# Attention and expert layer: ctx times wo one step ahead, with the loads, norms and banks to match

## What was changed

ctx_wo(0) is made ahead of inverse(0), and ctx_wo(b + 1) inside step b; value_wo is cut in two, and the transposes of the mixing matrix become a function of their own that writes to bank 3 (bank 6 in the last step). In steps 1 and 2 prefix comes behind ctx_wo(b + 1), in the last step behind attend. x of batches 2 and 3 and ctx of batches 2 and 3 are loaded ahead of the first store of x1; the statistics, the rsqrt and the norms of x 2 and x 3 are made a step earlier, as is the fold of ctx 3, now behind the rsqrt of x1 of batch 0. In the last step attend comes ahead of prefix.

```diff
@@ -215,6 +215,9 @@
         def log_bank(b):
             return LOGL if b == B - 1 else LOG
 
+        def mix_bank(b):
+            return INV if b == B - 1 else QEV
+
         s_cst, s_wqk, s_wvo, s_wr, s_b1, s_b2, s_w1 = [sem(n) for n in
             ("rest_of_constants_in", "wq_wk_in", "wv_wo_in", "wr_br_in", "b1_in", "b2_in", "w1_in")]
         s_fwd = sem("forward_transform_in")
@@ -312,6 +315,7 @@
             sp.dma_start(br_s[:, :], br.partition_broadcast(P)).then_inc(s_wr, 16)
             load_residual(0)
             load_residual(1)
+            load_x(2)
             sp.wait_ge(s_blank, 2)
             for k in range(SPARE):
                 a = E * REGION + k * TS
@@ -328,10 +332,10 @@
                 n = len(slots(t))
                 sp.dma_start(xg[:, r, 0:n, :], rows[bass.ds(a, n * P), :].rearrange("(s p) c -> p s c", p=P)).then_inc(s_xg[r], 16)
 
+            load_x(3)
+            load_ctx(2)
+            load_ctx(3)
             for b in range(B - 1):
-                if b + 2 < B:
-                    load_x(b + 2)
-                    load_ctx(b + 2)
                 x1_out(b)
                 if b + 2 < B:
                     load_residual(b + 2)
@@ -432,15 +436,17 @@
             nc.gpsimd.memset(sofar[:, 0, :], 0.0).then_inc(s_blank, 1)
             pool.wait_ge(s_cst, 16)
             cross_spectrum(0)
+            rsqrt(2, mv, vare, rstd, nmr, s_mv, s_rstd, s_xn)
             for b in range(B):
                 if b + 1 < B:
                     cross_spectrum(b + 1)
+                if b == 0:
+                    rsqrt(3, mv, vare, rstd, nmr, s_mv, s_rstd, s_xn)
                 if b + 2 < B:
-                    rsqrt(b + 2, mv, vare, rstd, nmr, s_mv, s_rstd, s_xn)
-                    if b + 2 != 2:
-                        fold_ctx(b + 2)
                     load_w1(b + 2)
                 rsqrt(b, mv2, vare2, rstd2, nmr2, s_mv2, s_rstd2, s_xhat)
+                if b == 0:
+                    fold_ctx(3)
                 if b:
                     scatter(b - 1)
 
@@ -555,7 +561,7 @@
 
             def copy_mix(b):
                 act.wait_ge(s_mt, b + 1)
-                nc_act(mixt[:, :, :], ps[:, INV, 0:D], ACT.Copy).then_inc(s_mtc, 1)
+                nc_act(mixt[:, :, :], ps[:, mix_bank(b), 0:D], ACT.Copy).then_inc(s_mtc, 1)
 
             def norm_x1(b):
                 if b >= 2:
@@ -639,15 +645,16 @@
             front(1, 1)
             act.wait_ge(s_b1x, 1)
             nc_act(b1t[:, :, :], ps[:, INV + 1, 0:E * HC], ACT.Copy).then_inc(s_b1t, 1)
+            copy_ctx_wo(0)
             evens_copy(0)
             exp_top(0)
+            norm_x(2)
             for b in range(B):
                 if b + 1 < B:
                     copy_k(b + 1)
                 if b == B - 1:
                     copy_xhat(b - 1)
                     split_w2(4 * b)
-                    copy_ctx_wo(b)
                     act.wait_ge(s_w1, 16 * E)
                     act.wait_ge(s_table, 1)
                     act.wait_ge(s_kq, 4 * B)
@@ -662,14 +669,14 @@
                     nc_act(gam[:, :], b1t[:, :, :], ACT.Gelu).then_inc(s_gam, 1)
                     act.wait_ge(s_gam, 1)
                     nc_act(gamhi[:, :], gam[:, :], ACT.Copy).then_inc(s_gamhi, 1)
-                if b < B - 1:
-                    copy_ctx_wo(b)
-                split_w2(4 * b + 1)
                 copy_value_wo(b, (0,))
                 copy_mix(b)
                 copy_value_wo(b, (1,))
-                if b + 2 < B:
-                    norm_x(b + 2)
+                if b + 1 < B:
+                    copy_ctx_wo(b + 1)
+                split_w2(4 * b + 1)
+                if b == 0:
+                    norm_x(3)
                 split_w2(4 * b + 2)
                 if b:
                     exp_gap(b - 1)
@@ -1102,6 +1109,7 @@
             stats_x(1)
             fold_x(1)
             products(0)
+            stats_x(2)
             dve.wait_ge(s_blank, 2)
             dve.wait_ge(s_wr, 32)
             dve.wait_ge(s_cst, 16)
@@ -1112,8 +1120,8 @@
                 if b == B - 1:
                     first_table()
                 split_w2(4 * b)
-                if b + 2 < B:
-                    stats_x(b + 2)
+                if b == 0:
+                    stats_x(3)
                 if b:
                     choose(b - 1)
                 if b == 0:
@@ -1234,9 +1242,8 @@
 
             def inverse(b, cs_=range(DC)):
                 pe.wait_ge(s_cross, 2 * b + 2)
-                if b:
-                    pe.wait_ge(s_mtc, b)
                 for c in cs_:
+                    pe.wait_ge(s_cwoc, 2 * b + c + 1)
                     w = slice(c * P, (c + 1) * P)
                     for eo, (g0, g1) in enumerate((("G_RE", "G_IE"), ("G_RO", "G_IO"))):
                         dst = ps[:, INV + c, eo * TS:(eo + 1) * TS]
@@ -1244,10 +1251,13 @@
                         last = mm(dst, cross[:, eo, 1, w], const(g1), start=False, stop=True)
                     last.then_inc(s_inv, 1)
 
-            def ctx_wo(b):
-
-                pe.wait_ge(s_corr, 2 * b + 2)
-                for c in range(DC):
+            def ctx_wo(b, cs_=range(DC)):
+
+                if b:
+                    pe.wait_ge(s_corr, 2 * b)
+                for c in cs_:
+                    if b == 0 and c == 1:
+                        pe.wait_ge(s_b1t, 1)
                     for half in range(2):
                         for k in range(2):
                             last = mm(ps[:, INV + c, half * D:(half + 1) * D],
@@ -1255,21 +1265,27 @@
                                       start=(k == 0), stop=(k == 1))
                     last.then_inc(s_cwo, 1)
 
-            def value_wo(b):
+            def transpose_mix(b):
 
                 if b + 1 < B:
-                    pe.wait_ge(s_prod, 2 * b + 4)
-                for c in range(DC):
-                    if c == 1:
-                        pe.wait_ge(s_mix, b + 1)
-                        for k in range(DC):
-                            last = nc.tensor.transpose(ps[:, INV, k * P:(k + 1) * P], mix[:, k, :], ident)
-                        last.then_inc(s_mt, 1)
-                    for d in range(DC):
-                        pe.wait_ge(s_cwoc, 2 * b + d + 1)
-                        last = mm(ps[:, ATT + c, :], wv_s[:, d, c * P:(c + 1) * P],
-                                  cwo[:, d, :, :].rearrange("p a n -> p (a n)"), start=(d == 0), stop=(d == DC - 1))
-                    last.then_inc(s_vwo, 1)
+                    pe.wait_ge(s_prod, 2 * b + 3)
+                pe.wait_ge(s_mix, b + 1)
+                for k in range(DC):
+                    last = nc.tensor.transpose(ps[:, mix_bank(b), k * P:(k + 1) * P], mix[:, k, :], ident)
+                last.then_inc(s_mt, 1)
+
+            def value_wo(b, c):
+
+                if b + 1 < B:
+                    if c == 0:
+                        pe.wait_ge(s_kev, 2 * b + 4)
+                    else:
+                        pe.wait_ge(s_prod, 2 * b + 4)
+                for d in range(DC):
+                    pe.wait_ge(s_cwoc, 2 * b + d + 1)
+                    last = mm(ps[:, ATT + c, :], wv_s[:, d, c * P:(c + 1) * P],
+                              cwo[:, d, :, :].rearrange("p a n -> p (a n)"), start=(d == 0), stop=(d == DC - 1))
+                last.then_inc(s_vwo, 1)
 
             def attend(b):
 
@@ -1284,7 +1300,7 @@
                 pe.wait_ge(s_xhat, b + 1)
                 if b == B - 1:
                     pe.wait_ge(s_x1, B)
-                    pe.wait_ge(s_cwoc, 2 * B)
+                    pe.wait_ge(s_corr, 2 * B)
                 for c in range(DC):
                     bank = ps[:, XH[c], :] if b == B - 1 else take_bank(use_of["xhat", b, c])
                     for i in range(NI):
@@ -1321,7 +1337,7 @@
                 if e < 2:
                     pe.wait_ge(s_prod, 2 * B)
                 else:
-                    pe.wait_ge(s_mtc, B)
+                    pe.wait_ge(s_corr, 2 * B)
                 dst = ps[:, CB[e // 2], (e % 2) * D:(e % 2 + 1) * D]
                 for h in hs_:
                     j = e * HC + h
@@ -1342,10 +1358,9 @@
             pe.wait_ge(s_cst, 16)
             pe.wait_ge(s_b1, 16)
             nc.tensor.transpose(ps[:, INV + 1, 0:E * HC], b1rows[:, :], const("IDENT", E * HC)[:, 0:E * HC]).then_inc(s_b1x, 1)
-            inverse(0, (0,))
-            pe.wait_ge(s_b1t, 1)
-            inverse(0, (1,))
             pe.wait_ge(s_wvo, 32)
+            ctx_wo(0)
+            inverse(0)
             pe.wait_ge(s_wr, 32)
             for b in range(B):
                 if b + 1 < B:
@@ -1355,13 +1370,23 @@
                     unmoved(1)
                 if b:
                     transpose_xhat(b - 1)
-                ctx_wo(b)
+                value_wo(b, 0)
                 if b:
                     logits(b - 1)
-                value_wo(b)
-                if b:
+                else:
+                    ctx_wo(1, (0,))
+                transpose_mix(b)
```

(11 more changed lines are left out.)

## The computation

```python
def attention(queries, keys, values, wq, wk, wv, wo):      # 16 heads of 16
    Q, K, V = heads(queries @ wq), heads(keys @ wk), heads(values @ wv)
    corr = irfft(rfft(Q) * conj(rfft(K)), n=512)           # over the tokens
    top_vals, top_idx = top_k(corr, 6)
    w = softmax(top_vals)
    out = sum(w[i] * roll(V, top_idx[i] % 16) for i in range(6))   # within a head
    return out @ wo

def experts(x, w1, b1, w2, b2, wr, br):
    topk_vals, topk_idx = top_k(x @ wr + br, 2)
    gates = softmax(topk_vals)
    y = gelu(x @ w1[e] + b1[e]) @ w2[e] + b2[e]            # every expert e
    c = gelu(b1) @ w2 + b2                                 # a row per expert
    return sum(gates * (y[topk_idx] - c[topk_idx] + c.sum(0)))

x = x + attention(layernorm(x), ctx, ctx, wq, wk, wv, wo)
x = x + experts(layernorm(x), w1, b1, w2, b2, wr, br)
```

## Baseline

| | before |
|---|---|
| median of 3 runs | 364.92 us (364.73 to 365.32) |
| the profiled execution's own time | 365.66 us |
| its span | 363.6 us |
| TensorE busy | 343.1 us (94%) |
| VectorE busy | 252.2 us (69%) |
| ScalarE busy | 217.3 us (60%) |
| GpSimd busy | 169.0 us (46%) |
| granted TensorE clock, mean | 0.99 |

### Profiler output for the unedited kernel

One profiled execution on the slowest core, in us unless ns is written; L12 is line 12 of the kernel. 1 busy time (PEld: TensorE's weight loads), 2 busy tenths in 40 slices (PEclk: granted clock), 3 DMA queues, 4 the chain that ended last, 5 costly groups with the idle time before them and its releaser, 6 DMA issues.

```text
span 363.6 us, 8196 instructions
## 1 busy us (share of the span) xinstructions
PE 343.1 (94%) x2463; PEld 319.5 (88%) x2464; DVE 252.2 (69%) x657; ACT 217.3 (60%) x438; POOL 169.0 (46%) x216
## 2 busy tenths in 40 slices
PE   7899999999989989999989999999999999999970
PEld 7798778778869689999988999999999999999960
DVE  4565788869799868979966665666656665567850
ACT  1432557456425557999387678667866686655450
POOL 3490611655817327178665424532454235424751
PEclk9999999999999999999999999999999999999996
DMA  8963354443523463173253233312331233112210
GB/s 279 387 202 108 102 188 163 130 131 153 183 86 111 136 194 105 47 206 61 47 119 60 16 58 58 48 16 50 58 53 16 42 44 41 30 17 31 29 14 0
DMA packets 25820, 34.70 MB, mean 95 GB/s; under 512 B 2976, under 2 KB 22336, under 8 KB 25792
## 3 DMA queue, kind: packets, MB, share of 16 engines
q0 software_dynamic: 7664, 12.67, 17.3%
q1 hardware_dynamic: 13776, 17.48, 15.2%
q10 hardware_dynamic: 4352, 4.20, 3.9%
HBM read 22.17 MB, written 12.56 MB: 96 GB/s over the span
## 4 chain that ended last, share of the span: by engine, by line
PE 76%; DMA 6%; DVE 5%; POOL 4%; issue 4%; ACT 1%; SPq 1%; DVEq 0%; ACTq 0%; POOLq 0%
PE banks L1421 8%; PE banks L1402 8%; PE banks L1420 8%; PE banks L1422 8%; PE banks L1403 8%; PE banks L1404 8%; PE banks L1230 8%; PE banks L1205 3%; PE banks L1253 3%; PE banks L1378 2%; PE banks L1399 2%; PE banks L1400 2%; DMA row_shift<-in_L_ffn_b 2%; POOL rows_by_expert L418 1%; DMA ctx_ring<-in_ctx 1%
## 5 line engine op out<-in xcount | busy, mean ns | idle before, releaser
L1420 PE MATMUL banks<-w2hi,hidden_hi 128*128 x280 | 78.9, 282 | 0.5 <-DVE hidden_lo L992 0.3
L1421 PE MATMUL banks<-w2lo,hidden_hi 128*128 x280 | 79.1, 283 | 0.0
L1422 PE MATMUL banks<-w2hi,hidden_lo 128*128 x280 | 79.1, 282 | 0.0
L1402 PE MATMUL banks<-xhat_hi,w1hi 128*128 128x256 f32 x256 | 73.8, 288 | 2.2 <-DVE rank L858 1.3
L992 DVE TENSOR_TENSOR hidden_lo<-hidden,hidden_hi 128x512 fp32r<-128x512 f32 (+1 forms) x76 | 48.6, 653 | 39.0 <-ACT hidden_hi L610 39.0
L1403 PE MATMUL banks<-xhat_lo,w1hi 128*128 128x256 f32 x256 | 72.4, 283 | 0.0
L1404 PE MATMUL banks<-xhat_hi,w1lo 128*128 128x256 f32 x256 | 72.4, 283 | 0.0
L455 POOL TENSOR_TENSOR y_gated<-y_shifted,gates_tile 128x256 f32<-128x256 f32 x35 | 31.9, 911 | 78.6 <-DVE y_shifted L1014 76.5
L464 POOL DMA_INDIRECT out<-y_gated,tokens_tile x35 | 57.4, 1641 | 15.7 <-issue 15.7
L623 ACT ACTIVATE hidden<-banks,b_tile 128x256 f32<-128x256 f32 x128 | 53.3, 467 | 17.1 <-PE banks L1404 16.7
L1420 PEld LDWEIGHTS banks<-w2hi,hidden_hi 128*128 128x128 f32 x280 | 53.2, 190 | 1.0 <-issue 1.0
(11 more groups left out here) (218 smaller groups left out, 646.1 us busy)
## 6 DMA issues: line engine op xcount, KB each, us to landing
rows_in<-rows_by_expert SPq DMA_DIRECT2D x16, 261.0 KB, 3.7
w1raw<-in_L_ffn_w POOLq DMA_DIRECT2D x4, 1024.0 KB, 6.6
w_stage<-in_L_ffn_w ACTq DMA_DIRECT2D x16, 256.0 KB, 3.0
x_ring<-in_x SPq DMA_DIRECT2D x4, 512.0 KB, 5.4
ctx_ring<-in_ctx SPq DMA_DIRECT2D x4, 512.0 KB, 4.7
residual_ring<-in_x SPq DMA_DIRECT2D x4, 512.0 KB, 7.9
out<-residual_ring SPq DMA_DIRECT2D x4, 512.0 KB, 2.6
rows_by_expert<-blank_row SPq DMA_DIRECT2D x6, 261.0 KB, 4.7
```

The lines of the kernel that those rows point to most:

```text
L1402: mm(dst, w1hi[:, r, c, w], xhi[:, r, c, :], start=(c == 0), stop=False)
L1420: mm(dst, hh, whi, start=(h == 0), stop=False)
L1421: mm(dst, hh, wlo, start=False, stop=False)
L1422: last = mm(dst, hl, whi, start=False, stop=(h == HC - 1))
```

## On the chip

The kernel now needs 1.1% more time.

| | before | after |
|---|---|---|
| median | 364.83 us (364.66 to 365.32, 4 runs) | 368.83 us (368.34 to 369.44, 4 runs) |
| ratio, 95% interval | | 1.0108 (1.0089 to 1.0128) |
| span of the profiled execution | 363.6 us | 367.1 us |
| TensorE busy | 343.1 us | 344.7 us |
| mean granted clock | 0.990 | 0.985 |

The medians are 4.0 us apart; the two profiled executions, at 365.66 and 369.10 us, are 3.44 us apart, as the one of before lay 0.8 us above its median. Of these 3.44 us, 3.31 us are there when the first expert tile's w1 matmuls end, which is when the transposes of xhat 3 start: 138.07 us before, 141.38 us after. The rest of the span is 225.5 us before and 225.7 us after.

What follows compares the result with a forecast made beforehand. TensorE was taken to set the pace from 13 to about 105 us, then the chain from attention 2's add; 364.9 + 1.9 = 366.8 us, less a little contention, gave 366.6 us, range 364.2 to 368.0.

Steps and rivals of the forecast that it cites:

- the head of the chain: End of step 2: the add of attention 2 at 105.77 us, to which the kernel's end was said to be chained.
- the removed waits: Last rows: TensorE's idle 0.52 us before front(3) and 1.06 us before prefix(1), both said to go.
- TensorE's delay: End of step 2: prefix(1) and attend(2) come 3.46 - 0.52 - 1.06 = 1.9 us later, behind one more ctx_wo.
- None of these links is shortened, so the tile starts 1.9 us later: From the add of attention 2 to the first expert tile: links not shortened, so the 1.9 us delay reaches the tile.
- The path through eight scatters and the b2 load: After the add: statistics, eight GpSimd scatters, transfer at 120.56 us, b2 load at 127.13 us, then VectorE releases the tile.
- The 133.65 us: First expert tile: the time before the change at which VectorE was said to release it, after waiting for b2.
- TensorE only idles there: Last step, ahead of attend(3): the 3.46 us no longer held there buys nothing, as the mix copy comes at 123.53 us.

## Review

### Why the prediction was wrong

The main cause of the 4.0 us: VectorE's add of attention 2, where both paths to the end of the first expert tile begin, starts 3.28 us later (109.05 us, before 105.77 us). The change set ctx_wo(3) ahead of the end of step 2 on TensorE and, in ScalarE's list, its copy ahead of a w2 split, so that the load of the next w2 rows went out at 104.06 us instead of 95.91 us. With that one split put back ahead of the copies in steps 0 to 2 the kernel took 366.91 us, 1.9 us less, and the add started at 107.08 us.

- **The direction and the head of the chain: right.** The forecast was that the time is lost at the end of step 2, through the add of attention 2, and not won by the removed waits. Both waits, 0.52 us for the folded ctx and 1.06 us for the counts of the chosen experts, did go, and bought nothing.
- **TensorE's delay: about right.** It said 1.9 us for prefix(1) and attend(2); prefix came 1.49 us later and attend 1.38 us (104.44 us less 103.06 us).
- **"None of these links is shortened, so the tile starts 1.9 us later": this step failed.** It carried TensorE's delay over to VectorE's add as it was. The link between them got longer. The add stands in VectorE's list behind the gates, which need ScalarE's exp, and behind a w2 subtraction, which needs ScalarE's split. VectorE waited 2.88 us and 0.61 us for these two, and the add came 3.28 us later, not 1.9 us. The diff showed `split_w2(4 * b + 1)` moved behind `copy_ctx_wo(b + 1)`; the prediction did not price it. With that line back the kernel took 366.91 us, near the forecast of 366.6 us, but in part by luck: the add was then 1.31 us later than before, not 1.9 us.
- **The path through eight scatters and the b2 load: only in part.** It is the one that ended last before the change, at the rank that the first tile waits for. That rank came 2.80 us later, but the end of the tile's w1 matmuls 3.31 us. After the change the other path from the same add ended last, over the top lags, the tile table, ScalarE's split of w1 and the mixing matrix to attend(3). The 133.65 us that the prediction took for the start of the tile was a restart: the tile's matmuls had started at 130.63 us and stood 1.32 us for the rank.
- **"TensorE only idles there", ahead of attend(3): incomplete.** It idled 2.69 us, and then had half its clock for 3.4 us, 1.7 us of lost work. Most of this was hidden behind the rank, which by the estimate from the profiles would have held the tile's end to 140.87 us in any case; it ended at 141.38 us, 0.51 us later. With the gap filled by matmuls from behind it, the profile had neither the idle time nor the low clock there, and the kernel took 370.18 us: the tile's rows and a b2 transfer of 7.07 us instead of 5.0 us were waited for instead.
- **The range, 364.2 to 368.0 us,** had no room for a second delay on top of the first, though the chain passes through three engines' lists in the step that the diff reorders.

The two reorderings are not a sum. The split moved late in the kernel before costs nothing (365.07 us); ctx_wo(3) put back alone returns 1.7 us; both back return 2.1 us, to 366.73 us. One reason is in the profiles: the late split also delays the add of attention 1 (82.79 us, with the split back 79.89 us), the scatters behind it and GpSimd's cross spectrum, and with ctx_wo(3) alone put back a VectorE subtraction that ran beside that cross spectrum took 2.27 us instead of 0.69 us. Of the 1.7 us left, the early x loads and norms are not the cause: alone in the kernel before they gave 364.78 us. A part is the wait ahead of prefix(1), longer because ctx_wo(2) too is done early: four useless matmuls in it gave 0.85 us back, and none of its twelve executions had a mean clock under 0.987. The cause of the last 0.8 us stays open; ctx_wo(1) and (2) a step ahead, ctx's loads and fold, and the other bank were not tried by themselves.

The Trainium skill's page Trainium Architecture — The Big Picture, section Inside one NeuronCore, says that each engine has its own instruction stream and that they meet only through semaphores. By that rule what stands in front of an instruction in its own list delays it though it has nothing to do with it, and the trace agrees: the exp of the gaps, whose input was there at 99.5 us, ran at 107.22 us.

### What to carry to other kernels

When work moves a step ahead on one engine, price the copies that go with it on the others: follow every list that the critical chain passes, and ask what now stands in front of each link, the issues of loads above all. Here a prefetch behind copies that wait for TensorE went out 8.15 us later. Follow both paths where a chain forks: the one that ended last before need not be the one that ends last after. Work that is taken ahead on a full engine is worth only what it fills; here it filled 1.6 us of idle time and pushed 3.46 us of matmuls in front of the chain that the end hangs on.

### What the runs showed of the hardware

TensorE's clock fell to one half after short waits. After a wait of 2.69 us it was down for 3.4 us; after one of 1.97 us, for 6.8 us in the profiled execution; after a wait of only 0.28 us, 16 matmuls of four columns and two transposes, in the kernel with the split back in steps 0 to 2, it fell again, and value_wo's second half took 3.53 us instead of 1.88 us:

```profile
119.95 0.51 PE L1277 MATMUL banks<-constants,mix 128*128 128x128 f32 x2
120.25 3.53 PE L1289 MATMUL banks<-ctx_wo,wv_s 128*128 128x512 f32 x4
```

There it cost nothing, since the mixing matrix was not ready before 124.7 us. But the same wait of 1.81 us ahead of prefix(1), in the kernel with ctx_wo(3) alone put back, left the clock at 1.00, and two of ten executions of the kernel before with the split late took 366.55 and 366.80 us at a mean clock of 0.983, the other eight 364.9 to 365.3 us at 0.988 to 0.992: it does not happen every time. The Trainium skill, TensorE: Matmul & The Clock Gate, section Part 1, knows two levels for one core's clock, 1.2 and 2.4 GHz; the records here agree: the granted clock is 0.50 or 1.00, and the values between in the stretches above are means over stretches in which it changed.

In the kernel with ctx_wo(3) alone put back, a VectorE subtraction of 128x512 took 2.27 us instead of 0.69 us while GpSimd worked on the cross spectrum, from 99.66 to 103.95 us. The Trainium skill, SBUF — State Buffer, section Who interferes with whom, has VectorE and GpSimd share one pair of ports under an exclusive lock. It says that a VectorE instruction with two SBUF inputs, as this subtraction is, contends with a GpSimd instruction that reads SBUF. The subtraction of 2.27 us agrees with a wait of this kind: in the kernel with both edits put back the same subtraction, started 0.13 us later, took 0.68 us, and there GpSimd had ended the cross spectrum at 100.57 us. But no run changed this alone, and not every overlap lengthens VectorE's side: in the changed kernel a subtraction at 69.21 us took 0.68 us, and GpSimd's operation, started at 69.22 us, took 1.25 us, against 0.73 us for the same one of the next batch:

```profile
69.22 1.25 POOL L409 TENSOR_TENSOR cross_spectrum<-cross_spectrum,products 128x256 f32<-128x256 f32 x1
...
100.70 0.73 POOL L409 TENSOR_TENSOR cross_spectrum<-cross_spectrum,products 128x256 f32<-128x256 f32 x1
```
